# Expert tiles of a gated attention and mixture-of-experts layer: second weight array read in place by TensorE

### What does this kernel compute?

```python
x = x + tanh(g_xattn) * xattn(ctx, ctx, layernorm(x), mask, W_merge, b_merge)

# feed-forward on h = layernorm(x), 4096 tokens, D = 128, E = 8 experts, F = 512
probs = softmax(h @ Wr)
expert = argmax(probs); p_max = max(probs)
out_e = gelu(h @ W1[e] + b1[e], approximate=False) @ W2[e] + b2[e]    # for the token's expert e
x = x + tanh(g_ffn) * p_max * out_e
```

### What does the change do?

The second weight array is no longer copied by VectorE: TensorE's down matmuls read it in the large array, at column offsets computed in TensorE's registers from the tile's expert. TensorE therefore loads the experts' numbers into its registers, six tiles at a time. The norm of a tile moves from ScalarE to VectorE. The gate and token columns are read from `hx` itself, which has eight buffers instead of six; index and output buffers are six instead of three. All hardware loops are written out for the 39 tiles, so waits are on constants. SyncE too loads its start rows six at a time. The three weight loads have a semaphore each.

```diff
+        def load_row(table_row, engine, top):
+            _, values = nc.values_load_multi_w_load_instructions(
+                table_row, engines=(engine,), min_val=0, max_val=top,
+                skip_runtime_bounds_check_because="experts and starts come from the counts, and lie in range by construction")
+            return values
...
 # ScalarE
-            def norm_tile(s, i=None):
-                sc.wait_ge(tile_in[s % STEP], lap(s, i, STEP) * 16 + 16)
-                if s >= UN:
-                    sc.wait_ge(t_turned, tile(s, i) - (UN - 1))
-                h = hx[s % STEP]
-                nc.scalar.activation(hln[s % UN][:, :], h[:, 0:D], ACT.Identity, bias=h[:, C_SHIFT:C_SHIFT + 1],
-                                     scale=h[:, C_RSTD:C_RSTD + 1]).then_inc(normed_t, 1)
...
 # VectorE
+            def norm_tile(s):
+                dve.wait_ge(tile_in[s % NH], 16 * (s // NH) + 16)
+                if s >= UN:
+                    dve.wait_ge(t_turned, s - UN + 1)
+                h = hx[s % NH]
+                nc.vector.tensor_scalar(hln[s % UN][:, :], h[:, 0:D], h[:, C_RSTD:C_RSTD + 1],
+                                        h[:, C_SHIFT:C_SHIFT + 1], ALU.mult, ALU.add).then_inc(normed_t, 1)
...
-                nc.vector.tensor_copy(gp[v][:, :], hx[v][:, C_GATE:C_TOK + 1])
...
-                if s >= STEP:
-                    dve.wait_ge(dn_done, tile(s, i) - (STEP - 1))
-                nc.vector.tensor_copy(w2s[v][:, :],
-                                      w2[:, bass.ds(e, 1), :].rearrange("p o f -> p (o f)")).then_inc(w2_staged, 1)
...
+            load_experts(0)
+            stage_weights(0)
+            norm_tile(0)
+            norm_tile(1)
+            for s in range(TILES + 4):
+                if s + 2 < TILES:
+                    norm_tile(s + 2)
+                if s < TILES:
+                    if s and s % ROW == 0:
+                        load_experts(s // ROW)
+                    if s:
+                        stage_weights(s)
+                    stage(s)
+                if s >= 4:
+                    finish(s - 4)
...
 # TensorE
+            def load_experts(row):
+                experts.extend(load_row(e_i[0:1, row, 0:ROW], mybir.EngineType.PE, E - 1))
...
-            def down(s, i=None):
+            def down(s):
                 u = s % UN
-                pe.wait_ge(gelu_done, tile(s, i) + 1)
-                pe.wait_ge(w2_staged, tile(s, i) + 1)
+                offsets = [pe.snap(experts[s] * F + P * c) for c in range(FC)]
+                pe.wait_ge(gelu_done, s + 1)
                 if s >= UN:
-                    pe.wait_ge(tile_done, tile(s, i) - (UN - 1))
+                    pe.wait_ge(tile_done, s - UN + 1)
                 for c in range(FC):
                     cs = slice(P * c, P * c + P)
-                    last = nc.tensor.matmul(dn_ps[u][:, 0:D], act[u][:, cs], w2s[s % STEP][:, cs], start=(c == 0),
+                    last = nc.tensor.matmul(dn_ps[u][:, 0:D], act[u][:, cs],
+                                            w2[:, bass.ds(offsets[c], P)], start=(c == 0),
                                             stop=(c == FC - 1))
                 last.then_inc(dn_done, 1)
...
+            load_experts(0)
+            pe.wait_ge(w2_in, 16)
+            for s in range(TILES + 2):
+                if s < TILES:
+                    turn(s)
+                if 1 <= s < TILES + 1:
+                    up(s - 1)
+                if s >= 2:
+                    down(s - 2)
+                    if s % ROW == ROW - 1 and s < TILES:
+                        load_experts((s + 1) // ROW)
```

More of the change, by code:

```diff
@@ L32 @@
 UN = 3
[L33 to L39, removed]
+ROW = 6
+ROWS = -(-TILES // ROW)
+SLOTS = ROWS * ROW
 EROW = 8
+NW = 3
+NH = 8
+NO = 6
+WIDE = F + FC
 REGION = TOKENS + P
@@ L83, in build @@
         mk = sb("mk", [P, B, S], U8)
-        w1 = sb("w1", [P, E, F + FC])
-        w2 = sb("w2", [P, E, F])
+        w1 = sb("w1", [P, E, WIDE])
+        w2 = sb("w2", [P, E * F])
         b2 = sb("b2", [P, E, D])
@@ L101, in build @@
         half = sb("half", [P, G])
-        t_f = sb("t_f", [P, ROWS * STEP])
+        t_f = sb("t_f", [P, SLOTS])
         p_f = sb("p_f", [P, 1])
@@ L152, in build @@
         dcnt = sb("dcnt", [P, E - 1])
[L153 to L164, removed]
+        past = sb("past", [P, SLOTS, E - 1])
+        tmp_a = sb("tmp_a", [P, SLOTS, E - 1])
+        tmp_b = sb("tmp_b", [P, SLOTS, E - 1])
+        ef = sb("ef", [P, SLOTS])
+        prior = sb("prior", [P, SLOTS])
+        nsel = sb("nsel", [P, SLOTS])
+        nsel2 = sb("nsel2", [P, SLOTS])
+        k1 = sb("k1", [P, SLOTS])
+        k128 = sb("k128", [P, SLOTS])
+        stf = sb("stf", [P, SLOTS])
+        thr = sb("thr", [P, SLOTS])
+        skip = sb("skip", [P, SLOTS])
         e_i = sb("e_i", [P, ROWS, EROW], I32)
[L166 to L170, removed]
+        st_i = sb("st_i", [P, SLOTS], I32)
+        hx = [sb(f"hx{u}", [P, PW]) for u in range(NH)]
+        ws = [sb(f"ws{u}", [P, WIDE]) for u in range(NW)]
+        xz = [sb(f"xz{u}", [P, D]) for u in range(ROW)]
         hln = [sb(f"hln{u}", [P, D]) for u in range(UN)]
         htt = [sb(f"htt{u}", [P, P]) for u in range(UN)]
-        w1s = [sb(f"w1s{u}", [P, F + FC]) for u in range(UN)]
-        w2s = [sb(f"w2s{u}", [P, F]) for u in range(STEP)]
         act = [sb(f"act{u}", [P, F]) for u in range(UN)]
-        oidx = [sb(f"oidx{u}", [P, 1], I32) for u in range(UN)]
-        ob = [sb(f"ob{u}", [P, D]) for u in range(UN)]
+        oidx = [sb(f"oidx{u}", [P, 1], I32) for u in range(NO)]
+        ob = [sb(f"ob{u}", [P, D]) for u in range(NO)]
         bank = [pb(f"bank{i}") for i in range(8)]
@@ L195, in build @@
         small_in = sem("small_in")
-        w_in = sem("w_in")
+        b2_in = sem("b2_in")
+        w2_in = sem("w2_in")
+        w1_in = sem("w1_in")
+        w1_staged = sem("w1_staged")
         zero_out = sem("zero_out")
@@ L247, in build @@
         tables = sem("tables")
-        tile_in = [sem(f"tile_in{u}") for u in range(STEP)]
+        staged = sem("staged")
+        tile_in = [sem(f"tile_in{u}") for u in range(NH)]
         normed_t = sem("normed_t")
-        w1_staged = sem("w1_staged")
-        w2_staged = sem("w2_staged")
-        staged = sem("staged")
         t_turned = sem("t_turned")
@@ L258, in build @@
         tile_done = sem("tile_done")
-        store_begun = sem("store_begun")
-        tile_out = [sem(f"tile_out{u}") for u in range(UN)]
+        tile_out = [sem(f"tile_out{u}") for u in range(NO)]
         def load_of(g):
             return next(i for i, (a, b) in enumerate(LOADS) if a <= g < b)
[L266 to L271, removed]
+        def load_row(table_row, engine, top):
[3 more added lines that the diff above has]
+            return values
         block = stack.enter_context(nc.Block())
@@ L289, in _ @@
                 load_in(what, i)
-            sp.dma_start(w1[:, :, :], w_1).then_inc(w_in, 16)
-            sp.dma_start(w2[:, :, :], w_2).then_inc(w_in, 16)
-            sp.dma_start(b2[:, :, :], b_2.partition_broadcast(P)).then_inc(w_in, 16)
+            sp.dma_start(w1[:, :, :], w_1).then_inc(w1_in, 16)
+            sp.dma_start(w2[:, :], w_2).then_inc(w2_in, 16)
+            sp.dma_start(b2[:, :, :], b_2.partition_broadcast(P)).then_inc(b2_in, 16)
             sp.wait_ge(consts, 1)
@@ L296, in _, with load_tokens @@
                          zrow[:, :].unsqueeze(1).broadcast_to([P, E, PW])).then_inc(zero_out, 16)
-            def start_of(s, i=None):
-                return sp.value_load(st_i[0:1, bass.ds(tile(s + LEAD, i), 1)], min_val=0, max_val=E * REGION - P)
-            def load(s, i, start):
-                if s >= STEP:
-                    sp.wait_ge(staged, tile(s, i) - (STEP - 1))
-                    sp.wait_ge(normed_t, tile(s, i) - (STEP - 1))
-                sp.dma_start(hx[s % STEP][:, :], table[bass.ds(start, P), :]).then_inc(tile_in[s % STEP], 16)
+            def load_tokens(s):
+                if s >= NH:
+                    sp.wait_ge(tile_done, s - NH + 1)
+                sp.dma_start(hx[s % NH][:, :], table[bass.ds(starts[s % ROW], P), :]).then_inc(tile_in[s % NH], 16)
             sp.wait_ge(tables, 1)
-            starts = [start_of(s) for s in range(UN)]
+            starts = load_row(st_i[0:1, 0:ROW], mybir.EngineType.SP, E * REGION - P)
             sp.wait_ge(zero_out, 16)
             sp.wait_ge(row_out, 16 * B)
[L314 to L318, removed]
+            for s in range(3):
+                load_tokens(s)
+            for s in range(3, TILES):
+                if s % ROW == 0:
+                    starts = load_row(st_i[0:1, s:s + ROW], mybir.EngineType.SP, E * REGION - P)
+                load_tokens(s)
         @block.gpsimd
@@ L348, in _ @@
             count_up(rows[:, :, C_TOK], [[S, B]], 0, 1)
-            count_up(t_f[:, :], [[1, ROWS * STEP]], -LEAD, 0)
+            count_up(t_f[:, :], [[1, SLOTS]], 0, 0)
```

(125 more changed lines are left out.)

### What does the profiler show before the change?

The page is one execution under the profiler, slowest core; times in us unless marked ns, Lnnn a source line. Parts: engine busy times, 40 slices in busy tenths (PEclk is TensorE's granted clock), DMA queues, the critical chain, the costliest instruction groups (busy, mean ns, idle before and its releaser), DMA issues.

```text
span 170.1 us, 4529 instructions
## 1 busy us (share of the span) xinstructions
PE 133.1 (78%) x1077; PEld 123.0 (72%) x1082; DVE 112.1 (66%) x532; ACT 107.8 (63%) x366; POOL 104.0 (61%) x135
## 2 busy tenths in 40 slices
PE   0276699997897696307899999999999999999600
PEld 0154498997897694302289999999999999999500
DVE  1558957997688667492647749679399496795200
ACT  3185568998874521300288888888898888888200
POOL 7488886478878887876003626737547367377520
PEclk9999659999999967555799999999999999999985
DMA  3999999931111020111222313313223133001000
GB/s 90 277 405 416 428 438 421 372 104 39 47 48 48 32 68 32 49 49 48 67 68 66 84 47 85 89 35 88 71 53 90 40 82 87 15 31 46 9 0 0
DMA packets 11997, 19.43 MB, mean 114 GB/s; under 512 B 2225, under 2 KB 8884, under 8 KB 11344
## 3 DMA queue, kind: packets, MB, share of 16 engines
q1 hardware_dynamic: 9680, 14.92, 25.7%
q0 software_dynamic: 2304, 4.37, 7.9%
HBM read 14.36 MB, written 5.37 MB: 116 GB/s over the span
## 4 chain that ended last, share of the span: by engine, by line
PE 48%; POOL 22%; issue 11%; DVE 7%; DMA 6%; ACT 1%; SPq 1%; POOLq 0%
PE bank L1040 20%; PE bank L1029 20%; POOL table L393 14%; POOL rows L372 4%; DMA xs<-in_x 3%; PE bank L1019 3%; PE bank L914 2%; DVE st L574 1%; DMA table<-rows,slot 1%; DMA hx<-table 1%; POOL r L366 1%; PE bank L929 1%; POOL out L430 1%; DVE wms L616 1%; POOL probe L379 1%
## 5 line engine op out<-in xcount | busy, mean ns | idle before, releaser
L430 POOL DMA_INDIRECT out<-ob,oidx x39 | 42.0, 1076 | 40.3 <-DVE ob L853 29.2
L540 ACT ACTIVATE act<-bank,w1s 128x128 f32<-128x128 f32 x156 | 44.5, 369 | 9.6 <-PE bank L1029 8.1
L1040 PE MATMUL bank<-w2s,act 128*128 128x128 f32 x312 | 41.4, 276 | 0.6 <-ACT act L540 0.6
L1029 PE MATMUL bank<-htt,w1s 128*128 128x128 f32 x312 | 41.2, 275 | 0.0
L1040 PEld LDWEIGHTS bank<-w2s,act 128*128 128x128 f32 x312 | 38.0, 192 | 0.9 <-ACT act L540 0.9
L1029 PEld LDWEIGHTS bank<-htt,w1s 128*128 128x128 f32 x312 | 37.9, 192 | 0.0
L393 POOL DMA_INDIRECT table<-rows,slot x32 | 31.7, 992 | 8.9 <-issue 8.6
L524 ACT ACTIVATE hln<-hx 128x128 f32<-128x128 f32 x39 | 19.8, 507 | 11.6 <-DMA hx<-table 11.6
L838 DVE COPY w1s<-w 128x516 f32 x39 | 18.0, 462 | 6.8 <-ACT act L540 3.7
L826 DVE COPY gp<-hx 128x2 f32<-128x2 f32 x39 | 6.6, 169 | 15.7 <-issue 14.4
L842 DVE COPY w2s<-w 128x512 f32 x39 | 16.2, 417 | 0.0
(11 more groups left out here) (115 smaller groups left out, 215.8 us busy)
## 6 DMA issues: line engine op xcount, KB each, us to landing
hx<-table SPq DMA_DIRECT2D x39, 67.0 KB
w<-in_w SPq DMA_DIRECT2D x1, 2064.0 KB, 17.8
w<-in_w SPq DMA_DIRECT2D x1, 2048.0 KB, 22.0
xs<-in_x SPq DMA_DIRECT2D x1, 1024.0 KB, 7.9
ct<-in_ctx_t SPq DMA_DIRECT2D x1, 1024.0 KB, 11.4
cn<-in_ctx_n SPq DMA_DIRECT2D x1, 1024.0 KB, 13.3
out<-ob,oidx POOLq DMA_INDIRECT x39
table<-zrow SPq DMA_DIRECT2D x1, 536.0 KB, 25.7
```

The costliest lines, as they stand in the source:

```text
L430: nc.gpsimd.indirect_dma_start(out=out, out_offset=bass.IndirectOffsetOnAxis(ap=oidx[u][:, 0:1].bitcast(U32), axis=0), in_=ob[u][:, :], in ...
L540: last = nc.scalar.activation(act[u][:, cs], up_ps[u][:, cs], ACT.Gelu, bias=w1s[u][:, F + c:F + c + 1])
L1029: last = nc.tensor.matmul(up_ps[u][:, cs], w1s[u][:, cs], htt[u][:, :], start=True, stop=True)
L1040: last = nc.tensor.matmul(dn_ps[u][:, 0:D], act[u][:, cs], w2s[s % STEP][:, cs], start=(c == 0), stop=(c == FC - 1))
```

### How fast was the old version?

| quantity | value |
|---|---|
| time, median of 3 runs | 170.96 us (169.99 to 171.93) |
| the profiled execution: time, span | 172.0 us, 170.1 us |
| TensorE matmuls busy | 133.1 us (78%) |
| VectorE busy | 112.1 us (66%) |
| ScalarE busy | 107.8 us (63%) |
| GpSimd busy | 104.0 us (61%) |
| TensorE, 100 to 150 us of the span | 10.00 us busy in each 10 us, granted clock 1.00 |
| ScalarE, 110 to 120 us | 8.90 us busy |
| VectorE, 110 to 120 us | 7.84 us busy |
| chain that ended last, from 66 us on | up matmuls 32.7%, down matmuls 32.9%, turns 4.1% |

### What was expected?

The prediction took TensorE to bound the kernel where the change acts. It summed 171.0 + 7.5 (six later loads) + 0.5 (first load) - 1.0 (start and tail) to 178 us, range 170 to 185 us.

### What happened to the run time?

The kernel now needs 0.69% more time.

| quantity | before | after |
|---|---|---|
| time, median of 20 runs | 171.19 us | 172.38 us |
| ratio, 95% interval | | 1.0069 (1.004 to 1.0097) |
| the profiled execution: time, span | 172.0, 170.1 us | 172.11, 169.5 us |
| turn of tile 3 to turn of tile 38 | 66.35 us | 67.76 us |
| last down matmuls begin to last store begins | 2.36 us | 1.89 us |

The change makes the kernel slower by 0.7%, about 1.2 us, which lies within 1% of the time before. The two spans point the other way, since single executions spread: the spans of the runs compared lie between 168.2 and 170.4 us before, and between 169.2 and 171.2 us after. So the two traces are compared by stretches of the expert part, not from their start.

What follows compares the result with a forecast made beforehand.

Steps and rivals of the forecast that it cites:

- TensorE is the bound, and work taken off VectorE and ScalarE gains nothing: Expert part: TensorE runs without gap, 1.89 us a tile, 73.9 us for 39; relieving VectorE and ScalarE does not shorten it.
- nothing behind a register load is dispatched: TensorE's sequencer: while it loads six registers from SBUF, no later instruction can be dispatched.
- a load lasts 2.16 to 2.43 us; 1.2 to 1.3 us of each shows, 7.5 us in all: TensorE's six later loads: priced from VectorE's stand of 2.16 and 2.43 us, each adds 1.2 to 1.3 us, 7.5 in all.
- at most 0.9 us of a load is covered: TensorE at each load: queued down matmuls, running 0.9 to 1.0 us, hide at most about 0.9 us of it.
- offset arithmetic hides under the up matmuls: TensorE, each tile: computing four offset registers should fit under the up matmuls.
- 0.5 us lost at the first load: TensorE after the warm-up: the first register load may cost 0.5 us at the start.
- about 1 us regained at start and tail: Norms on VectorE and a tail with six store buffers instead of three give back about 1 us.
- The rival: TensorE's queue or a short unchecked load keeps matmuls back to back: 169 us; over 1% faster had chance 0.17.

### Why was the prediction right in direction and wrong in size?

The main cause of the measured 1.2 us is that TensorE, which runs without a gap in this part, now stops at each of six register loads in the tile sequence. They cost 1.41 us: between the turns of tile 3 and tile 38 the kernel took 66.35 us before and 67.76 us after. All of it is lost at the loads; elsewhere in the changed kernel the turns stand 1.89 or 1.90 us apart, as before. The stretch took 66.35 us again when the six loads were taken out of the changed kernel, with most of the offset arithmetic, which brought the median from 172.38 to 171.42 us. That is less than 1.41 us, but the intervals of the two ratios overlap.

The forecast was 178 us, in a range of 170 to 185 us, with a chance of 0.65 for over 1% slower. The measured 0.7% slower is within 1%, which had a chance of 0.18.

- **Forecast: TensorE is the bound, and work taken off VectorE and ScalarE gains nothing.** Right. With the loads out and VectorE and ScalarE as in the changed kernel, the stretch is as long as before, and the whole kernel is within measurement of it (ratio 1.002, 0.9985 to 1.0054). The forecast's 73.9 us for 39 tiles is a slip of rounding: at 1.89 us each they are 73.7 us.
- **Forecast: nothing behind a register load is dispatched.** Right. Five loads issued a second time added 4.41 us, 0.88 us each.
- **Forecast: a load lasts 2.16 to 2.43 us; 1.2 to 1.3 us of each shows, 7.5 us in all.** This is the step that failed. What showed was 0.24 us a load. The 2.16 us was read from VectorE's gap, and there the load was followed by twelve instructions that check the six values. The change loads without checks, and the forecast named that only in its rival. The trace of the kernel before already had the load by itself: 0.81 us on VectorE. On TensorE the six later loads lasted 0.81 to 0.93 us. With the checks put back on TensorE's loads, each cost 1.90 us and the kernel took 182.63 us. The term was also rounded low: 2.43 us less the 0.9 us of cover leaves 1.5 us, not 1.3 us.
- **Forecast: at most 0.9 us of a load is covered.** It held, and for the reason given. A tile's first offset operation waits for its gelu (all 39 start 0.04 us after the gelu ends), the load comes behind the tile's down matmuls, and these 0.89 us are all that runs meanwhile. The next turn starts 0.16 or 0.17 us after the load ends. So 0.88 less 0.24 leaves about 0.64 us covered: most of a short load, and a small part of a long one. The Trainium skill, page "Advanced Engine Details and Errata", section "Engine Queue Depths", gives TensorE a queue of 64 instructions. By that rule, a sequencer that far ahead would hide a load of 0.88 us; here the wait for the gelu kept it from running that far ahead.
- **Forecast: offset arithmetic hides under the up matmuls.** Right for the running tiles: between loads the changed kernel's turns stand as close as with constant offsets. At the first and at the last down matmuls, where nothing is queued, it costs 0.09 us each.
- **Forecast: 0.5 us lost at the first load.** Not seen. From warm-up to first turn it took 6.33 and 6.55 us in two traces before, 6.43 us after.
- **Forecast: about 1 us regained at start and tail.** About half came. The start gained nothing beyond the spread of two traces before. The last store begins 0.47 us sooner after the last down matmuls, but not because six output buffers end a wait: the result is no earlier, and GpSimd issues its store 0.28 us after the result instead of 0.81 us. Two things changed on GpSimd, the loop written out and a semaphore increment dropped from the wait ahead of each store. Which of them gains this was not tried, and the cause stays open between them. The index computation's wait for a store would matter elsewhere: in the kernel before with all loops but GpSimd's written out it grew to 1.79 us and held the last store back.
- **The rival: the queue is deep enough or the unchecked load short enough that matmuls stay back to back, 169 us.** Half of it held. The load was short, but the matmuls did not stay back to back. With the loads out they did, and the kernel took 171.42 us, not 169.

The sum from the warm-up on, against the two traces before: -0.23 and -0.02 us from the warm-up to turn 3, where the two traces before differ by 0.21 us themselves; +1.41 for the loads; +0.09 from turn 38 to the last down matmuls; -0.47 and -0.48 at the tail; +0.17 and +0.19 from the last store to the end of the span, 8.70 us instead of 8.53 and 8.51. The time outside the span also rose, from 1.90 to 2.13 us in the medians, +0.23. Together that is 1.2 and 1.4 us beside a measured 1.2. The last two terms were seen in every variant of the changed kernel and not in the kernel before with loops written out; their cause stays open.

### What carries over to other kernels?

On the engine that bounds this kernel, a register load was a stop in instruction dispatch, and reading an operand in place by register offset gained nothing, since the copy it replaced was not on the path. Price such a load by the load's own row in the trace and not by the gap around it: here twelve check instructions weighed twice as much as the load, and were what a neighbouring engine's gap mostly showed. Look also at what the load stands behind. Here it came after a wait, so that only 0.89 us of matmuls covered it; an earlier place in the tile's sequence was not tried. Judge a nearly full TensorE by starts and counts, not by busy time.

### What did the runs show of the hardware that was not expected?

- One load of six registers holds TensorE's sequencer about 0.88 us; twelve check instructions behind it add 1.67 us, 0.14 us each.
- With offsets computed in registers, the wait for the gelu sits on the first of a tile's offset operations, which the sequencer executes itself; with constant offsets it sits on the first weight load of the down matmuls. So the first down matmul after an idle wait starts 0.14 us after the gelu ends (158.77, 158.91) and 0.05 us after it without the arithmetic (157.47, 157.52, with the six loads out).
- Most stores of GpSimd (38 and 34 of 39) began 0.81 to 0.83 us after their result where the wait was an instruction of its own, and 0.27 or 0.28 us after it where the store carried the wait.
- Even a stop of 0.1 to 0.2 us costs again just after it: the interval following each load was 1.98 or 1.99 us instead of 1.895, and 1.98 to 2.00 us after stops of 1.8 us with the checks. Why is not shown. The up matmuls behind the stop show it too, 1.12 us for eight instead of 1.06.
- Matmuls with offsets from registers ran at the same pace as with constants, 0.90 us from the start of eight down matmuls to the next turn (101.47 to 102.37 in the changed kernel) against 0.89 us with constants (101.19 to 102.08), both at a granted clock of 1.00.
- The first half of the kernel, which the change leaves alone but for the semaphores of the weight loads, put the start of the warm-up anywhere from 76.1 to 77.8 us in eight traces. The spread of single executions is larger than the effect studied here.
